# The first attention of a two-layer network: side work in smaller pieces, an added step in its chains, and one mask product per bank

### Which function is being tuned?

```python
csim = where(cmask, q @ ck.T * SCALE, NEG)         # compressed: 33 block keys
c_out = softmax(csim) @ cv
imp = softmax(mean over the 4 heads of a group of csim)
sel_vals, sel_idx = top_k(imp, 8)                  # 8 blocks of 16 keys, and the own block
f_out = softmax(where(fmask, rq @ fk.T * SCALE, NEG)) @ fv       # the selected blocks
s_out = softmax(where(smask, rq @ kw.T * SCALE, NEG)) @ vw       # a window of 64
out = (g0 * c_out + g1 * f_out + g2 * s_out) @ w_out
```

### Which lines change?

VectorE's generators now yield either `None`, the end of a piece as before, or 1, the end of a bit inside a piece. `Side` runs the first bit of a piece where a piece was run before, and one further bit behind each maximum. Chains of all engines have one or two yields more, and `want` is raised from 27 and 54 pieces to 33 and 63. `fold` and `project` get buffers of their own (`to`, `tmp`) in place of parts of `t1`. In `probe` the heads of a bank are computed one after the other and one product adds the mask to all of them, its mask operand repeated by a broadcast; the transposed masks are kept once and broadcast in place of four copies.

```diff
+            class Side:
+                def __init__(self, gens):
+                    self.gens, self.open = gens, False
+                def bit(self):
+                    if self.open:
+                        self.open = next(self.gens, None) is not None
+                def piece(self):
+                    while self.open:
+                        self.bit()
+                    self.open = True
+                    self.bit()
...
                     if u == 0 and b < 8:
-                        gens = both(compressed(b, 1), compressed(b, 2), compressed(b, 3),
-                                    *((prepare(b + 1), compressed(b + 1, 0)) if b < 7 else ()))
+                        while side.open:
+                            side.bit()
+                        side = Side(both(compressed(b, 1), compressed(b, 2), compressed(b, 3),
+                                         *((prepare(b + 1), compressed(b + 1, 0)) if b < 7 else ())))
...
-                    want = (1.8 * (u + 1) if u < 15 else 27 + 27 * (u - 14) / 15) if b < 8 else 0
+                    want = (2.2 * (u + 1) if u < 15 else 33 + 30 * (u - 14) / 15) if b < 8 else 0
...
-                    order = [(k / parts, next, gens, None) for k in range(parts)]
+                    order = [(k / parts, side.piece) for k in range(parts)]
...
                     for w in sorted(order, key=lambda w: w[0]):
                         w[1](*w[2:])
+                        if w[1] is probe:
+                            side.bit()
...
                 def probe(b, u, kind, gs):
...
                     for k, g in enumerate(gs):
-                        o = n * k
-                        e.matmul(p[:, o:o + n], Q6[0:rows, 4 * hh + g, qc],
-                                 K6[0:rows, y, kind, hh, 128 * i + 128 - n:128 * i + 128], start=True, stop=False)
-                        if kind:
-                            e.matmul(p[:, o:o + n], identb[:], smask[:, 192 - n:192], start=False, stop=True
-                                     ).then_inc(pe.sem, pe.mark(("top", b, u, kind, gs[0])))
-                        else:
-                            e.matmul(p[:, o + n - 128:o + n], identb[:], cmask[:], start=False, stop=True
-                                     ).then_inc(pe.sem, pe.mark(("top", b, u, kind, gs[0])))
+                        e.matmul(p[:, n * k:n * k + n], Q6[0:rows, 4 * hh + g, qc],
+                                 K6[0:rows, y, kind, hh, 128 * i + 128 - n:128 * i + 128], start=(k == 0), stop=False)
+                    w = n if kind else 128
+                    mask = smask[:, 192 - n:192] if kind else cmask[:]
+                    e.matmul(p[:, 0:n * len(gs)].rearrange("p (g k) -> p g k", k=n)[:, :, n - w:n], identb[:],
+                             mask.unsqueeze(1).to_broadcast([128, len(gs), w]), start=False, stop=True
+                             ).then_inc(pe.sem, pe.mark(("top", b, u, kind, gs[0])))
...
                 def compressed(b, i):
...
                     yield
                     yield
+                    yield
                     e.wait_ge(act.sem, act.at(("eC", b, i)))
...
                     yield
                     yield
+                    yield
                     p, old = RM.take(dve, ("selT", b, i))
...
                         e.max(m8[:, hh, :], imn[:, hh, :]).then_inc(dve.sem, dve.tick())
                     yield
                     chain(e, dve)
                     for hh in range(8):
                         e.match_replace(rp[:, hh, :], m8[:, hh, :], imn[:, hh, :], -1.0).then_inc(dve.sem, dve.tick())
+                        if hh == 3:
+                            yield 1
+                    yield
                     chain(e, dve)
                     e.tensor_scalar(rp[:], rp[:], 0.0, NEG, ALU.is_ge, ALU.mult).then_inc(dve.sem, dve.tick())
                     e.tensor_scalar(imn[:], imn[:], 1e-10, NEG, ALU.is_le, ALU.mult).then_inc(dve.sem, dve.tick())
+                    yield 1
```

More of the change, by code:

```diff
@@ L120, in consts @@
     c["cmask"] = cm.astype(bf)
-    c["cmaskT"] = np.tile(cm.T, (1, 4)).astype(bf)
+    c["cmaskT"] = np.ascontiguousarray(cm.T).astype(bf)
     k = np.arange(256)
@@ L129, in consts @@
     early = np.where(p[:, None] <= q64[None], 0.0, NEG)
-    c["smaskT"] = np.stack([np.tile(np.concatenate([t, late], 1), (1, 4)) for t in (early, late)], 1).astype(bf)
+    c["smaskT"] = np.stack([np.concatenate([t, late], 1) for t in (early, late)], 1).astype(bf)
     c["identb"] = np.eye(128).astype(bf)
@@ L457, in phase_a @@
             cmask = sb("cmask", [128, 128], BF16)
-            cmaskT = sb("cmaskT", [128, 512], BF16)
+            cmaskT = sb("cmaskT", [128, 128], BF16)
             smask = sb("smask", [128, 192], BF16)
-            smaskT = sb("smaskT", [128, 2, 512], BF16)
+            smaskT = sb("smaskT", [128, 2, 128], BF16)
             tok = sb("tok", [128, 32], U32)
@@ L500, in phase_a @@
             zz = sb("zz", [128, 16])
-            to = t1[:, 256:384]
+            to = sb("to", [128, 128])
             oT = sb("oT", [128, 2, 128])
-            tmp = t1[:, 0:256]
+            tmp = sb("tmp", [128, 256])
             pe, dve, act, c_in = sig("a_tensor"), sig("a_vector"), sig("a_scalar"), sig("a_inputs")
@@ L559, in multiply @@
                             due.append((s + 3, close, b))
-                due, first, ended, ran = [], 0, 0, 0
+                due, first, ended, ran, side = [], 0, 0, 0, Side(iter(()))
                 for _ in both(prepare(0), compressed(0, 0)):
@@ L608, in prepare @@
                     y = b % 2
-                    for _ in range(7):
+                    for _ in range(8):
                         yield
@@ L652, in compressed @@
                                         ).then_inc(c_q6[i % 2].sem, c_q6[i % 2].mark(("q6", b, i), 16))
-                    for _ in range(8):
+                    for _ in range(10):
                         yield
@@ L862, in score @@
                                        Q6[0:rows, 4 * hh:4 * hh + 4, 128 * i:128 * i + 128], start=True, stop=not masked)
-                        mk = smaskT[:, 0, :] if kind else cmaskT[:]
+                        mk = smaskT[:, 0, :] if kind else cmaskT[:, :]
                     else:
@@ L871, in score @@
                     if masked:
-                        mm_ = e.matmul(p[:, :], identb[:], mk, start=False, stop=True)
+                        mm_ = e.matmul(p.rearrange("p (g a) -> p g a", g=4), identb[:],
+                                       mk.unsqueeze(1).to_broadcast([128, 4, 128]), start=False, stop=True)
                     mm_.then_inc(pe.sem, pe.mark(("exp", n, q4)))
@@ L979, in compressed @@
                                      ).then_inc(act.sem, act.mark(("eT", b, i, half)))
-                    yield
-                    yield
-                    yield
+                    for _ in range(4):
+                        yield
                 def moved(b, i):
@@ L1034, in split3, with split3_bits @@
                     e.tensor_copy(dst[2], rest).then_inc(dve.sem, dve.mark(step))
+                def split3_bits(dst, src, rest, step):
+                    chain(e, dve)
+                    e.tensor_copy(dst[0], src).then_inc(dve.sem, dve.tick())
+                    chain(e, dve)
+                    e.tensor_tensor(rest, src, dst[0], ALU.subtract).then_inc(dve.sem, dve.tick())
+                    yield 1
+                    chain(e, dve)
+                    e.tensor_copy(dst[1], rest).then_inc(dve.sem, dve.tick())
+                    chain(e, dve)
+                    e.tensor_tensor(rest, rest, dst[1], ALU.subtract).then_inc(dve.sem, dve.tick())
+                    yield 1
+                    chain(e, dve)
+                    e.tensor_copy(dst[2], rest).then_inc(dve.sem, dve.mark(step))
                 def prepare(b):
@@ L1043, in prepare @@
                     e.wait_ge(c_mb[y].sem, c_mb[y].at(("mod", b)))
-                    dve_normalise(e, act, dve, b, X, h, mb)
+                    for k in range(4):
+                        dve_normalise(e, act, dve, b, X, h, mb, (k,))
+                        if k < 3:
+                            yield 1
+                    yield
                     yield
@@ L1067, in prepare @@
                         e.wait_ge(c_s.sem, c_s.at(("s", b - 1)))
-                    split3([qsp[0:64, s, 2, :] for s in range(3)], rq[0:64, :], t1[0:64, :], ("ks", b))
+                    yield from split3_bits([qsp[0:64, s, 2, :] for s in range(3)], rq[0:64, :], t1[0:64, :], ("ks", b))
                     yield
@@ L1080, in prepare @@
                         yield
-                        split3([qsp[:, s, x, :] for s in range(3)], rq[:], t1[:], ("qs", b, x))
+                        yield from split3_bits([qsp[:, s, x, :] for s in range(3)], rq[:], t1[:], ("qs", b, x))
                         yield
@@ L1128, in compressed @@
                     for q4 in range(4):
+                        if q4 % 2:
+                            yield 1
```

(7 more changed lines are left out.)

### What does the profiler show before the change?

How to read it: one execution, slowest core, us unless ns; L and a number is a source line. 1 busy time by engine, 2 the same in 40 slices (tenths; PEclk the granted TensorE clock), 3 DMA queues, 4 the chain that set the end, 5 groups by cost and what they waited for, 6 DMA issues and landing times.

```text
span 5582.3 us, 70547 instructions
## 1 busy us (share of the span) xinstructions
PE 4509.8 (81%) x24322; PEld 2694.0 (48%) x24322; DVE 3139.8 (56%) x7197; ACT 1935.0 (35%) x4453; POOL 2108.7 (38%) x1896
## 2 busy tenths in 40 slices
PE   4687878787878788689884898898989889858996
PEld 2444444344444444277552454444445444437775
DVE  6666666666666666545763555656555564532223
ACT  0133333333333233332221444444444444431111
POOL 1000000000000000053401777777677777757885
PEclk6688888888888888899997999999999999979998
DMA  3111111111111110377304111111111111127888
GB/s 97 17 27 26 24 27 23 27 23 27 24 26 25 22 26 14 91 203 204 89 11 154 30 42 30 49 23 41 40 37 38 34 45 23 39 60 198 207 203 224
DMA packets 332125, 358.94 MB, mean 64 GB/s; under 512 B 177199, under 2 KB 257735, under 8 KB 330903
## 3 DMA queue, kind: packets, MB, share of 16 engines
q1 hardware_dynamic: 280888, 276.81, 19.1%
q0 software_dynamic: 47984, 76.34, 6.9%
q10 hardware_dynamic: 2898, 1.27, 0.1%
HBM read 212.64 MB, written 81.89 MB: 53 GB/s over the span
## 4 chain that ended last, share of the span: by engine, by line
PE 58%; DVE 25%; DMA 5%; issue 4%; POOL 3%; ACT 3%; SPq 1%; ACTq 0%; DVEq 0%; POOLq 0%
PE PS L2094 6%; PE PS L2062 5%; PE PS L2047 5%; DVE a_mm L1208 4%; PE PS L2077 4%; PE PS L833 4%; PE PS L893 4%; DMA e_xg<-hrow,e_mt 4%; PE PS L2104 3%; PE PS L1554 2%; PE PS L700 2%; DVE d_t L2260 2%; PE PS L861 2%; PE PS L816 2%; PE PS L2065 2%
## 5 line engine op out<-in xcount | busy, mean ns | idle before, releaser
L2332 POOL TENSOR_SCALAR d_ef<-d_ef,d_zr 128x128 f32<-128x128 f32 (+3 forms) x1024 | 1100.2, 1090 | 202.1 <-DVE d_zr L2276 197.5
L1208 DVE TENSOR_REDUCE a_mm<-PS 128x2 f32<-128x384 f32 (+4 forms) x1152 | 686.0, 614 | 599.2 <-PE PS L836 334.4
L997 ACT ACTIVATE a_PT<-PS 128x512 f32<-128x512 f32 x896 | 519.1, 599 | 838.2 <-PE PS L872 520.3
L1261 POOL DMA_INDIRECT list<-a_tok,slots x64 | 62.2, 972 | 1957.0 <-ACT a_PT L997 1907.7
L833 PE MATMUL PS<-a_K,a_Q 96*128 96x192 bf16 (+4 forms) x2048 | 538.2, 304 | 248.8 <-DVE a_mm L1208 199.6
L2267 DVE TENSOR_REDUCE d_nm<-PS 128x2 f32<-128x768 f32 (+3 forms) x512 | 420.6, 821 | 476.9 <-PE PS L2065 475.2
L2145 ACT ACTIVATE d_ef<-PS,d_nm 128x128 f32<-128x128 f32 (+3 forms) x1024 | 528.8, 524 | 358.7 <-DVE d_zr L2276 315.1
L833 PEld LDWEIGHTS PS<-a_K,a_Q 80*128 80x128 bf16 (+1 forms) x2048 | 217.9, 107 | 611.3 <-DVE a_mm L1208 362.7
L2062 PE MATMUL PS<-d_k,d_q 64*128 64x128 f32 (+3 forms) x2048 | 423.4, 491 | 97.5 <-DVE d_t L2260 71.2
L2077 PE MATMUL PS<-ident,d_ef 128*128 128x128 f32 x2560 | 373.4, 281 | 58.5 <-DVE d_tf L2285 24.8
L2094 PE MATMUL PS<-d_tf,d_vt 128*64 128x512 f32 x1280 | 337.5, 661 | 66.9 <-DVE d_tf L2285 53.1
(11 more groups left out here) (344 smaller groups left out, 8226.7 us busy)
## 6 DMA issues: line engine op xcount, KB each, us to landing
e_we<-in_exp SPq DMA_DIRECT2D x79, 768.0 KB, 5.3
d_q<-d_rr SPq DMA_DIRECT2D x512, 64.0 KB, 2.0
bc_big<-in_exp SPq DMA_DIRECT2D x63, 384.0 KB, 4.4
d_k<-d_rr SPq DMA_DIRECT2D x256, 64.0 KB, 2.0
yrow<-bc_ob SPq DMA_DIRECT2D x63, 256.0 KB, 4.7
a_Q<-scr SPq DMA_DIRECT2D x384, 32.0 KB
scr<-a_qsp SPq DMA_DIRECT2D x24, 384.0 KB, 3.0
acc<-d_zero POOLq DMA_DIRECT2D x2, 4352.0 KB, 37.4
```

The lines of the kernel that those rows point to most:

```text
L997: e.activation(PT[:, 4 * (n % 2) + q4, :], RS.of(("exp", n, q4))[:, :], ACT.Exp, scale=S0).then_inc(act.sem, act.mark(("exp", n, q4)))
L1208: e.tensor_reduce(mm[:, i % 2, kind, c:c + len(gs)], RP.of(("top", b, u, kind, gs[0]))[:, 0:len(gs) * n].rearrange("p (g k) -> p g k", g=l ...
L2332: e.tensor_scalar(ef[:, n % 7, r, 0:nk], ef[:, n % 7, r, 0:nk], zr[:, n % 7, r:r + 1], None, ALU.mult).then_inc(pool_.sem, pool_.mark(("p" ...
```

### What were the times without the change?

| | before |
|---|---|
| time, median of 3 | 5634.36 us (5630.2 to 5639.15) |
| the profiled execution's own time, span | 5584.1 us, 5582.3 us |
| PE busy, share of the span | 4509.8 us (81%) |
| DVE busy | 3139.8 us (56%) |
| ACT busy | 1935.0 us (35%) |
| L1208, the maxima: busy, idle before | 686.0 us, 599.2 us |
| PE in the 140 to 2250 us of the first attention: L833, L836, L839 busy | 532.2, 233.7, 213.8 us |
| granted TensorE clock, 560 to 1000 us | 0.84 |

### What happened to the run time?

New time over old: 0.9559, so faster.

| | before | after |
|---|---|---|
| time, median | 5634.57 us (5630.2 to 5639.15) | 5385.48 us (5380.8 to 5392.03) |
| ratio, 95% interval | | 0.9559 [0.9542, 0.9575] |
| profiled execution's span | 5582.3 us | 5384.2 us |
| first attention, 140 us to the last maximum | 2123 us | 1868 us |
| of it TensorE busy, and at rest (the difference) | 1666.8, 456.2 us | 1564.4, 303.6 us |

The change saved 249 us, and the first attention is 255 us shorter in the traces. The two spans differ by only 198 us: in the profiled execution of before the second stage, from the last maximum to the first transposition of the later layer, took 729 us, where the trace of after shows 783 us and the six experiments 777 to 782 us. That stage does not touch the change, and the timed runs of before do not show the shorter time.

The account below looks back on a forecast made before the run. In the first attention no engine was taken as full: TensorE and VectorE hold each other up over two banks. Savings of 80 and 53 us, less 40 given back, took 93 off 5634: 5541 us, range 5450 to 5640.

Parts of the forecast that it names:

- The extra step takes half of 105.8 us, 53 us: First attention: an extra step between selb, or the exponentials, and their transposes removes half of TensorE's 105.8 us waits, 53 us.
- 40% of the waits for maxima, 80 us: First attention: side pieces of about 1 us let a maximum come between, saving 40% of TensorE's 199.6 us waits, 80 us.
- another way to a slower kernel: Small pieces behind maxima, waiting for TensorE or ScalarE, delay the next maximum: waits up 50 us, 5684 us; slower: chance 0.16.
- 40 us given back: First attention: some of the gain comes back as waits for other engines, 40 us taken off the saving.
- The clock, left out of the sum: First attention: less rest for TensorE may lift its granted clock, 0.84 in the stretch shown; no size counted.
- The merged masks are worth little: Probes: the merged mask product streams as many columns, with fewer weight loads that overlap anyway; counted as nothing.

### Why the prediction got the direction right and the size wrong

The prediction was 5541 us, in a range of 5450 to 5640; the time is 5385 us. The gain of 249 us is 2.7 times the 93 us forecast.

- **The main cause.** It is the added distance, of one or two side pieces, between what a side chain makes and the TensorE work that wants it, together with the compressed scores leaving their banks one piece earlier. With these added to merged masks, on pieces of the old size and without bits, the kernel took 5410.6 us against 5625.5 us with merged masks alone: 215 us. The waits of TensorE for the chain's results went from 174.5 us before to 23.1 us in the change. (The 215 us also hold the folds' and projections' own buffers, the transposed masks kept once and the larger number of pieces due per step, which were not tried alone.)
- **"The extra step takes half of 105.8 us, 53 us": the step that failed by size.** The waits for the selection and the exponentials went almost wholly (105.8 to 6.9 us), not by half. The added step is one side piece. By an estimate from the length of a batch (2123 us over 8 batches of 54 pieces before, 1868 us over 8 batches of 63 after) a piece comes every 4.9 or 3.7 us, and the 50 waits were 2.1 us long in the mean and 5.5 us at most, so that one piece covers nearly all of them. The exponentials have one piece more at both of their hand-overs, from VectorE to ScalarE and from there to TensorE. And two waits of the same kind were left out of the sum, 68.7 us for banks with compressed scores, which fell to 16.2 us.
- **"40% of the waits for maxima, 80 us": the mechanism held in the waits and failed in the time.** The bits, pieces of side work split so that a maximum can come between, by themselves cut those waits by 40% (199.6 to 120.5 us) and made the kernel 87 us slower (5725.0 us), because every maximum between two bits makes the chain later, and its consumers stood where they had stood: the wait for the selection rose from 57.7 to 110.6 us. The prediction had another way to a slower kernel, that a small piece which waits holds the next maximum up; but the waits for maxima fell in that run. It also did not see that the added steps hide most of what the bits delay. In the change as made the waits for maxima fell by only 28 us, and without the bits it is faster still: 5355.7 us.
- **"40 us given back" as waits for other engines: this term held.** Other waits of TensorE rose by some 38 us, those for ScalarE's exponentials in `a_PT` the most (3.5 to 24.7 us). Even so the rest of TensorE fell by 153 us (456.2 to 303.6), against the 93 us of the sum, and its busy time fell by another 102 us.
- **The clock, left out of the sum.** The granted clock rose from 0.83 to 0.89. With the masks added per head, so with the same products as before, TensorE was busy 1583.4 us in place of 1666.8 us: 83 us of the gain that the sum had at nothing. The prediction named this as possible and gave it no term.
- **"The merged masks are worth little": nearly so.** Alone they gave 13 us (ratio 0.998 [0.997, 0.9989]), and taken out of the change they cost 17 us.

By the medians of the runs, in order: merged masks 13 us, added steps 215, the two smaller pieces on top 55, the bits 30 lost. That is 253 us, of 249 measured; as before itself differed by some 8 us between the rounds of these runs, each share is good to about that.

Why the bits still lose 30 us where the added steps are there is only half known. TensorE rested no more with them (303.6 us, against 316.3 us without) but was busy longer (1564.4 against 1518.7 us) at a clock of 0.89 in place of 0.90. Why the clock is lower was not tried.

### What carries over to other kernels?

Where engines run one fixed order and pass work in a circle, look first at how many pieces lie between a producer and its consumer, and give each chain the distance that its waits ask for; here the added latency cost less than the waits that it removed. Cutting work finer to serve one consumer earlier can make the chain that was cut later, as the bits did here: add the distance first, then cut, and measure each alone. And a wait that is taken away on TensorE can also change the clock at which the rest runs, so a sum of waits may be a lower bound.

### What did the runs show of the hardware?

TensorE's clock falls within the first attention again and again, four times between 1150 and 1270 us of the kernel before. Windows of 4 us around one of these falls (the last three columns are the granted clock, the DMA share and GB/s):

```profile
1170.00:1174.00 4.00, 2.86 (x18) 1.39 (x19) 1.98 (x4) 0.74 (x2) 0.00 (x0) 1.00 0.21 42
1174.00:1178.00 4.00, 2.50 (x22) 1.66 (x20) 2.55 (x6) 1.19 (x2) 0.96 (x1) 1.00 0.73 57
1178.00:1182.00 4.00, 2.16 (x24) 0.96 (x24) 3.93 (x6) 0.60 (x1) 0.00 (x0) 1.00 0.15 12
1182.00:1186.00 4.00, 3.00 (x12) 1.68 (x13) 3.12 (x10) 0.00 (x0) 0.00 (x0) 0.55 0.00 0
1186.00:1190.00 4.00, 3.51 (x14) 2.14 (x13) 3.68 (x12) 2.49 (x5) 0.00 (x0) 0.50 0.00 0
```

TensorE was busy 2.86, 2.50 and 2.16 us of 4 at the full clock, 2.4 GHz, before the clock went to half, 1.2 GHz; finer windows put the fall at about 1182.4 us, within a wait of 2.58 us for a maximum that ended at 1182.74. The same product of a probe (80x512) lasted 0.39 us at 1179.38 and 0.61 us at 1187.04. The Trainium skill ("TensorE: Matmul & The Clock Gate", Part 1) says that the slow clock is the array's default and that activity releases it; these rows agree in that the fall follows stretches in which it rested.

But the sum of the rest alone does not set the clock. In the kernel with the bits left out of the change, TensorE rested more than in the change itself (316.3 against 303.6 us) and was busy shorter with the same products (1518.7 against 1564.4 us), at a clock of 0.90 in place of 0.89. What sets it there was not tried. Window over its first attention:

```profile
140.00:1975.00 1835.00, 1518.68 (x9444) 804.79 (x9445) 1399.35 (x3761) 715.60 (x1267) 65.98 (x64) 0.90 0.17 27
```

Such a comparison needs traces with all their records. With merged masks alone the window of the first attention holds 9316 products against 9437 weight loads, where the kernel with the smaller pieces as well has 9445 and 9446. The records of some 120 products are missing from the first, so that its busy time of 1626.5 us is too small and the rest worked out from it too large:

```profile
140.00:2248.00 2108.00, 1626.53 (x9316) 861.57 (x9437) 1395.40 (x3743) 720.69 (x1266) 62.39 (x64) 0.85 0.14 24
```
